# Wd as plain integer transfers and casts on GpSimd, in place of casting transfers

## What was changed

SyncE loads Wd as int32, one chunk of 128x1024 at a time (512 KB), alternately into a new buffer and into `th`, the gate's buffer, which is idle at that time. GpSimd casts each chunk into its place in `wd`. A load waits for the cast of the chunk two before it. SyncE's first load waits for the first values matmuls (`p_v`); its saves of the query/key tiles stand between the sixth and seventh and between the fourteenth and fifteenth chunk.

```diff
+        wdi = sb("wdi", E, I32)
...
+        def wd_ints(m):
+
+            return th[:].bitcast(I32) if m % 2 else wdi[:]
...
-            for last, tiles in ((4, (0, 1, 2, 3)), (7, (6, 7, 4, 5))):
+            def load_wd(m):
+
+                if m >= 2:
+                    sq.wait_ge(g_w, m - 1)
+                sq.dma_start(out=wd_ints(m),
+                             in_=wd_in[:, m * E:(m + 1) * E]).then_inc(d_wdi[m % 2], 16)
+
+            def keep_qk(last, tiles):
+
                 sq.wait_ge(p_k, QK_NO[1, last])
                 for c in tiles:
                     sq.dma_start(out=wqk_s[c], in_=qk_first(c)).then_inc(d_kqk[c], 16)
+
+            sq.wait_ge(p_v, 1)
+            for m in range(6):
+                load_wd(m)
+            keep_qk(4, (0, 1, 2, 3))
+            for m in range(6, 14):
+                load_wd(m)
+            keep_qk(7, (6, 7, 4, 5))
+            for m in range(14, MCH):
+                load_wd(m)
...
-            def load_wd(q):
-                if q >= 10:
-                    g.wait_ge(p_k, QK_NO[1, q - 4])
-                    g.wait_ge(d_kqk[q - 4], 16)
-                g.dma_start(out=wd[:, q * 2048:(q + 1) * 2048],
-                            in_=wd_in[:, q * 2048:(q + 1) * 2048]).then_inc(d_wd, 16)
+            def cast_wd(m):
+                if m >= 20:
+                    c = 6 + (m - 20) // 2
+                    g.wait_ge(p_k, QK_NO[1, c])
+                    g.wait_ge(d_kqk[c], 16)
+                g.wait_ge(d_wdi[m % 2], 16 * (m // 2 + 1))
+                g.tensor_copy(wd[:, m * E:(m + 1) * E], wd_ints(m)).then_inc(g_w, 1)
...
-            for q in range(5):
-                load_wd(q)
+            for m in range(4):
+                cast_wd(m)
             g.wait_ge(d_bout, 16)
             for l in range(4):
                 add_bias(l)
-            for q in range(5, 10):
-                load_wd(q)
-            for l in range(2):
+            for m in range(4, 20):
+                cast_wd(m)
+            for l in range(4):
                 rstd1(l)
-            for q in range(10, MCH // 2):
-                load_wd(q)
-            for l in range(2, 4):
-                rstd1(l)
+                cast_wd(20 + l)
             for j in range(RING, MCH):
                 load_cast(("gu", 0, j))
...
-                            tn.wait_ge(d_wd, 16 * (MCH // 2))
+                            tn.wait_ge(g_w, MCH)
...
+                if f == 0:
+                    ac.wait_ge(g_w, MCH)
```

More of the change, by code:

```diff
@@ L203, in sem @@
             return en(nc.semaphore(name))
-        d_const, d_wv, d_wo, d_wd, d_xT = sem("d_const"), sem("d_wv"), sem("d_wo"), sem("d_wd"), sem("d_xT")
+        d_const, d_wv, d_wo, d_xT = sem("d_const"), sem("d_wv"), sem("d_wo"), sem("d_xT")
+        d_wdi = [sem("d_wdi%d" % i) for i in range(2)]
         d_qk = [sem("d_qk%d" % i) for i in range(NU)]
@@ L226, in build_nc @@
         v_nb, v_nf, v_r2, v_bn2, v_mv2, v_n2 = (sem("v_" + n) for n in ("nb", "nf", "r2", "bn2", "mv2", "n2"))
+        g_w = sem("g_w")
         g_init, g_x, g_e1, g_rs1, g_e2, g_rs2 = (sem("g_" + n) for n in ("init", "x", "e1", "rs1", "e2", "rs2"))
```

## The program it belongs to

```python
x = layernorm(x + attention(x, W_qkv, b_qkv, W_out, b_out))   # softmax inside blocks of 64 tokens
gate = einsum('bsd,hd->bsh', x, w_gate / 127)                 # w_*: int32, HIDDEN = 3072, DIM = 1024
up   = einsum('bsd,hd->bsh', x, w_up / 127)
x = layernorm(x + einsum('bsh,dh->bsd', silu(gate) * up, w_down / 127))
```

## The kernel as it stood

| what | before |
|---|---|
| time, median of 3 runs | 1535.52 us (1531.51 to 1558.87) |
| profiled execution: its own time / its span | 1537.13 / 1535.6 us |
| TensorE busy, granted clock | 1474.3 us (96%), 0.991 |
| GpSimd busy | 214.0 us (14%) |
| 0 to 40 us: TensorE busy, clock, share of the DMA engines | 23.09 us, 1.00, 0.99 |
| 80 to 120 us | 38.44 us, 1.00, 1.03 |
| 120 to 160 us | 30.76 us, 0.87, 1.03 |
| 160 to 200 us | 39.21 us, 1.00, 0.93 |
| `ring<-wgu_s`, SyncE's plain 512 KB load, median of 144 in the whole run | 3.8 us to landing |

### Its profile

How to read it: one execution, slowest core, us unless ns; L and a number is a source line. 1 busy time by engine, 2 the same in 40 slices (tenths; PEclk the granted TensorE clock), 3 DMA queues, 4 the chain that set the end, 5 groups by cost and what they waited for, 6 DMA issues and landing times.

```text
span 1535.6 us, 24426 instructions; the slowest of 8 cores (1525.3 to 1535.6 us)
## 1 busy us (share of the span) xinstructions
PE 1474.3 (96%) x8681; PEld 676.8 (44%) x8832; DVE 700.3 (46%) x1121; ACT 339.6 (22%) x537; POOL 214.0 (14%) x310
## 2 busy tenths in 40 slices
PE   5997999989999989999999999999999999999997
PEld 2443444434444434444444444444444444444443
DVE  1244655345543445434555255542554435555332
ACT  2442330223201322013310233102330023300110
POOL 4301123112021010230002200022000210011001
PEclk9998999999999999999999999999999999999999
DMA  9999997298663796234452445424562355414411
GB/s 146 209 203 167 145 231 165 58 201 182 150 144 89 207 173 170 76 119 146 149 162 67 134 152 163 126 69 143 168 183 83 76 163 164 150 55 131 154 43 55
DMA packets 108581, 213.98 MB, mean 139 GB/s; under 512 B 57648, under 2 KB 61744, under 8 KB 107440
## 3 DMA queue, kind: packets, MB, share of 16 engines
q1 hardware_dynamic: 84000, 130.09, 28.5%
q0 software_dynamic: 24464, 82.32, 26.8%
HBM read 214.48 MB, written 33.55 MB: 162 GB/s over the span
## 4 chain that ended last, share of the span: by engine, by line
PE 91%; DMA 6%; issue 2%; DVE 1%; POOL 0%; POOLq 0%; ACT 0%; SPq 0%; DVEq 0%; ACTq 0%
PE ps_f L680 40%; PE ps_f L698 21%; PE ps_a L553 13%; PE ps_a L628 7%; PE ps_a L531 7%; DMA ring<-wgu 3%; DMA xT_s<-xT 1%; DMA ring<-wqk_s 1%; PE ps_s L612 1%; PE ps_s L581 1%; DVE hT L1012 0%; DVE pm L990 0%; PE ps_s L643 0%; PE ps_t L594 0%; DVE bn L1067 0%
## 5 line engine op out<-in xcount | busy, mean ns | idle before, releaser
L680 PE MATMUL ps_f<-x1T,ring 128*128 128x512 bf16 x2986 | 679.3, 381 | 21.0 <-DMA ring<-wgu 8.9
L680 PEld LDWEIGHTS ps_f<-x1T,ring 128*128 128x128 bf16 x3072 | 295.4, 98 | 362.2 <-issue 19.2
L698 PE MATMUL ps_f<-wd_s,hT 128*128 128x512 bf16 x1504 | 333.6, 379 | 1.7
L999 DVE SCALAR_TENSOR_TENSOR th<-th,ps_f 128x512 f32<-128x512 f32 x192 | 132.0, 687 | 401.3 <-ACT th L882 401.3
L698 PEld LDWEIGHTS ps_f<-wd_s,hT 128*128 128x128 bf16 x1536 | 150.2, 98 | 180.5
L882 ACT ACTIVATE th<-ps_f 128x512 f32<-128x512 f32 x192 | 114.6, 597 | 408.3 <-PE ps_f L680 408.3
L553 PE MATMUL ps_a<-xT_s,ring 128*128 128x512 bf16 x767 | 175.0, 381 | 4.4 <-DMA ring<-wqk_s 4.3
L1012 DVE TENSOR_TENSOR hT<-th,ps_f 128x512 bf16<-128x512 f32 x192 | 132.0, 688 | 67.3 <-PE ps_f L680 66.1
L1059 DVE SCALAR_TENSOR_TENSOR x<-ps_f,x 128x512 f32<-128x512 f32 x64 | 44.3, 692 | 178.9 <-PE ps_f L698 178.9
L553 PEld LDWEIGHTS ps_a<-xT_s,ring 128*128 128x128 bf16 x768 | 75.4, 98 | 96.2 <-issue 6.7
L819 ACT ACTIVATE vt<-ps_a 128x512 bf16<-128x512 f32 x64 | 38.2, 597 | 354.1 <-PE ps_a L531 354.1
(11 more groups left out here) (57 smaller groups left out, 700.3 us busy)
## 6 DMA issues: line engine op xcount, KB each, us to landing
ring<-wgu_s SPq DMA_DIRECT2D x144, 512.0 KB, 3.8
ring<-wgu POOLq DMA_DIRECT2D x48, 512.0 KB, 9.6
ring<-wqk_s SPq DMA_DIRECT2D x48, 512.0 KB, 3.9
x<-x POOLq DMA_DIRECT2D x32, 512.0 KB, 6.8
y<-x POOLq DMA_DIRECT2D x32, 512.0 KB, 3.0
wgu_s<-ring SPq DMA_DIRECT2D x24, 512.0 KB, 7.7
xT_s<-xT POOLq DMA_DIRECT2D x7, 1024.0 KB, 11.3
wd_s<-wd POOLq DMA_DIRECT2D x12, 512.0 KB, 68.3
```

The costliest lines, as they stand in the source:

```text
L680: i = tn.matmul(ps_f[:, b:b + 512], w[:, wi * 1024 + k * 128:wi * 1024 + (k + 1) * 128], x1T[:, k * 512:(k + 1) * 512], start=(k == 0), st ...
L698: i = tn.matmul(ps_f[:, b:b + 512], hT[:, m * 512 + l * 128:m * 512 + (l + 1) * 128], wd[:, m * E + half * 512:m * E + (half + 1) * 512], ...
L999: v.scalar_tensor_tensor(t, t, 1.0, ps_f[:, b:b + 512], ALU.add, ALU.mult).then_inc(v_st, 1)
```

## Expected

The prediction took the first 150 us as bound by transfers: +42 us shift of x1's transposes, less 12 us saved, plus some 4 us of lower clock, makes +34 us, for 1570 us, between 1540 and 1612.

## Measured

Run time went up by 2.0%.

The changed kernel takes 1562.49 to 1564.54 us (three executions), the kernel before 1531.51 and 1535.52 us (two); the ratio is 1.0202, with a 95% interval of 1.0183 to 1.022. The change makes the kernel slower by 2.0%; whether by more than 2% the interval leaves open. (The medians over all executions, 1564.05 and 1547.19 us, contain executions in which some cores ran at a lower clock; the ratio leaves those out.) The profiled execution took 1564.54 us, and its slowest core's span is 1563.0 us.

The account below looks back on a forecast made before the run.

Parts of the forecast that it names:

- The twentieth cast was to end at 50.5 + 20 x 5.0 = 150 us: GpSimd's chain ahead of the first rstd1: chunks start near 50.5 us, twenty casts at 5.0 us each, end at 150 us.
- The step: Chain of Wd chunks: with two alternating buffers each costs half of one load plus one cast, 5.0 us.
- A cast was priced at 2.3 us: GpSimd's cast of one Wd chunk: about the cost of a bias add, 9.26 / 4 = 2.3 us.
- a load was priced at 7.7 us: SyncE's plain 512 KB load of a Wd chunk: 7.7 us in the contended stretch.
- the saves, which the prediction named without a price: Eight Wqk saves in SyncE's queue between the chunks, 17.3 us each when four go at once, push the chain later.
- The transposes of x1 were to shift by 42 us: TensorE's transposes of x1, at 113.05 us before, wait for the delayed rstd1: +42 us.
- some 12 us were to be taken: Sixth gate/up tile, no longer queued behind Wd's casting transfers: 8.9 us of wait and some 3 us of lower clock saved.
- 4 us of lower clock: TensorE after the new idle time: some 4 us added by running at the lower clock.
- The sum was forecast at +34 us: Net shift of TensorE's work: +42 us, less 12 us saved, plus some 4 us of lower clock, +34 us.
- Behind that TensorE was to give nothing back: After the shift TensorE is busy to the end, so the +34 us stays in the kernel's time.
- The way to no loss: Rival: chunks load at uncontended 3.8 us, 3.1 us each, twentieth cast near 112 us, time about 1527 us; within 2%: 0.40.
- emptier queues: Near the end of the chain of chunks, emptier queues pull it earlier; no size given.

## Review

### Why the prediction was right

The forecast was 1570 us, within 1540 to 1612, most likely slower by over 2%; measured were 1562 to 1565 us, 2.0% slower. The interval of 1.83 to 2.2% does not decide whether it is over 2%.

The main cause of the outcome is that the change puts a chain of SyncE's loads and GpSimd's casts ahead of rstd1 in GpSimd's program. The first rstd1 moved from 108.62 to 153.02 us, right behind the twentieth cast, and TensorE waited 41.4 us for the x1 that depends on it. With rstd1 taken ahead of the chain, the first tanh freed from it, and all loads and casts kept, that wait was gone (x1's first transpose at 113.75 instead of 155.04 us) and the ratio to before fell from 1.0202 to 1.0099. What remained was 18.7 us of waits for gate/up tiles, whose loads then stood behind casts on GpSimd.

Point by point:

- The twentieth cast was to end at 50.5 + 20 x 5.0 = 150 us. It ended at 153.05 us, 5.1 us a chunk from 50.94 us. The step held, but the figure was luck: its terms were off and cancelled. A cast was priced at 2.3 us, like a bias add, and took 1.04 us; a load was priced at 7.7 us and took 7.1 to 7.7. Half the sum of a load (7.4) and a cast makes 4.2 us, or 84 us for twenty, 135 us on the clock. Of the other 18 us, 7 were the saves, which the prediction named without a price: with the saves moved behind the chunks the twentieth cast ended 7 us earlier. It did not name the four bias adds, which take 9.72 us in the middle of the casts; no run took them out.
- The transposes of x1 were to shift by 42 us. Measured: 42.2 us.
- From this some 12 us were to be taken, since the sixth gate/up tile no longer waits, and 4 us of lower clock to be added. That wait, 8.9 us, is gone, and between the first gate matmul and the first down projection 10.9 us came back. After the new idle time the first sixteen matmuls took 5.83 instead of 3.45 us, and gates began 44.9 instead of 42.2 us late: 2.7 us. The sum was forecast at +34 us; the first down projection is 34.0 us late in the two profiled cores, and 32.8 us by the median of all eight.
- Behind that TensorE was to give nothing back. In the two profiled executions the median core's span grew by 34 us as well; the slowest core's grew by 27.4 us, because one core of the execution before was 7 us slower than its fellows (4.9 us of it waits for gate/up tiles behind 420 us). The metric goes by the slowest core, so the forecast of 1570 us lies a little above the measured time.
- The way to no loss, chunks at 3.1 us each by the uncontended time of a load, occurred only at the end: the last four casts ahead of rstd1 came 3.0 us apart, as the prediction had it for emptier queues. On the whole, chunks that streamed with no cast to wait for still took 5.5 us each.

What the prediction did not see is a second gate of the same height. The int32 chunks land in the gate's buffer, so the first tanh waits for the last cast. With rstd1 alone taken ahead, TensorE waited 40.6 us there and the kernel stayed at 1567 us. And traffic sets more than half of the wait, through the length of the chain: with a sixteenth of each chunk's bytes the wait before x1 was 17.6 us. With the saves behind the chunks the kernel took 1558 to 1559 us, and starting the chunks 35 us earlier on top of that gained nothing (1558 to 1561 us): x landed 12 us later than before the change, the bias adds held up the casts behind them, and TensorE waited 6.4 us for Wv. By itself the traffic seems no dearer than before: with nothing waiting for the casts but loads placed after them, the tile waits outside that coupling were 8.8 us, against 8.9 us with the casting transfers. A kernel without any coupling was not run, so that last comparison rests on a subtraction of one 10.6 us wait.

### What to carry to other kernels

A transfer that converts on its way cost its issuing engine one issue here, 0.53 us of GpSimd; once the conversion was an instruction, all of the engine's program behind it waited for every landing. Before moving work onto an in-order engine, list what stands behind it there and when that was due, here rstd1 at 108.62 us and a chain that ends at 150. And look at each borrowed buffer as a wait of its own: freeing one of two gates that open at the same time gained nothing here (a ratio of 1.0201 beside 1.0202).

### What the runs showed of the hardware

GpSimd's cast of 128x1024 from int32 to bf16 took 1.04 us, less than half of its f32 add of the same shape (2.35 us). And the moved bias adds slowed VectorE. VectorE's timeline after:

```profile
76.04 2.32 DVE L1014 TENSOR_TENSOR pm<-eb,ercp 128x512 bf16<-128x512 bf16 x1 [0.17 <-DVE ercp L1009]
...
83.24 2.50 DVE L1014 TENSOR_TENSOR pm<-eb,ercp 128x512 bf16<-128x512 bf16 x1 [0.17 <-DVE ercp L1009]
...
90.85 0.69 DVE L1014 TENSOR_TENSOR pm<-eb,ercp 128x512 bf16<-128x512 bf16 x1 [0.17 <-DVE ercp L1009]
```

Two of these multiplies took 2.32 and 2.50 us instead of 0.69 us, and both lie in the 75.47 to 85.2 us in which GpSimd adds the bias. Before, the adds ran from 60.32 to 69.6 us, the first multiply after them at 75.42 us, and the multiplies took 0.69 us. In each case one of the two waited for the other to end: the multiply of 76.04 us ended 0.55 us behind the first add (77.81 us), and the second add took 2.78 us instead of 2.34. In the kernel with rstd1 and the first tanh freed from the chain, a multiply that started at 83.50 us, 0.02 us ahead of an add, took its 0.69 us and the add 2.88 us. The Trainium skill's SBUF — State Buffer, section Who interferes with whom, states that a VectorE instruction with two SBUF inputs contends with a GpSimd instruction that reads SBUF. The trace agrees, with 2.32 and 2.50 us beside 0.69 us; TensorE stayed busy through it, so it cost nothing here.
